# Order of the adjacency blocks in a three-product graph kernel: column 0 in front of row 1

**Profile.** One profiled execution on the slowest core, in us unless ns is written; L12 is line 12 of the kernel. 1 busy time (PEld: TensorE's weight loads), 2 busy tenths in 40 slices (PEclk: granted clock), 3 DMA queues, 4 the chain that ended last, 5 costly groups with the idle time before them and its releaser, 6 DMA issues.

```text
span 1471.7 us, 16482 instructions
## 1 busy us (share of the span) xinstructions
PE 1420.8 (97%) x6884; PEld 478.9 (33%) x6884; DVE 540.5 (37%) x956; ACT 104.2 (7%) x251; POOL 0.2 (0%) x4
## 2 busy tenths in 40 slices
PE   5889999999999999999999999999999999999985
PEld 1223333333333333333333333333333333333322
DVE  6222122221322322334668532343150414141888
ACT  1000000000000000000031110010010000000133
POOL 0000000000000000000000000000000000000000
PEclk9999999999999999999999999999999999999988
DMA  9999999999999999999899999999999999999930
GB/s 378 422 420 422 420 421 421 395 419 369 410 389 368 388 397 378 367 365 363 298 400 420 421 421 411 405 373 363 406 374 366 410 361 418 357 418 359 414 124 29
DMA packets 78553, 554.25 MB, mean 377 GB/s; under 512 B 8720, under 2 KB 10896, under 8 KB 11408
## 3 DMA queue, kind: packets, MB, share of 16 engines
q1 hardware_dynamic: 78480, 553.20, 93.5%
HBM read 551.07 MB, written 2.10 MB: 376 GB/s over the span
## 4 chain that ended last, share of the span: by engine, by line
PE 90%; DMA 5%; DVE 3%; SPq 1%; issue 1%; DVEq 0%
PE acc L693 53%; PE acc L698 34%; DMA raw<-in_blocks 5%; PE ps L744 1%; PE ps L738 1%; PE ps L740 1%; PE ps L720 1%; PE ps L708 1%; DVE zh L612 1%; DVE part L538 0%; DVE part L529 0%; PE ps L750 0%; SPq L377 0%; DVE n L597 0%; DVE n L618 0%
## 5 line engine op out<-in xcount | busy, mean ns | idle before, releaser
L693 PE MATMUL acc<-raw,y 128*64 128x512 f32 x3584 | 781.2, 593 | 0.6 <-DMA raw<-in_blocks 0.6
L698 PE MATMUL acc<-raw,y 128*64 128x512 f32 x2560 | 578.4, 601 | 22.7 <-DMA raw<-in_blocks 22.7
L693 PEld LDWEIGHTS acc<-raw,y 128*64 128x64 f32 x3584 | 255.3, 137 | 499.5 <-issue 498.6
L698 PEld LDWEIGHTS acc<-raw,y 128*64 128x64 f32 x2560 | 179.0, 138 | 387.5 <-issue 353.1
L529 DVE TENSOR_TENSOR part<-acc,part 64x512 f32<-64x512 f32 x200 | 137.0, 685 | 258.8 <-PE acc L698 244.9
L530 DVE COPY part<-acc 64x512 f32<-64x512 f32 x19 | 13.0, 684 | 339.9 <-PE acc L693 335.0
L538 DVE TENSOR_TENSOR part<-acc,part 64x512 f32<-64x512 f32 x192 | 132.8, 692 | 6.6
L547 DVE TENSOR_TENSOR part<-acc,part 128x512 f32<-128x512 f32 x91 | 62.9, 691 | 171.6 <-PE acc L693 171.4
L404 ACT ACTIVATE st<-st 128x4 f32<-128x4 f32 x16 | 3.3, 205 | 700.0 <-DVE st L581 700.0
L412 ACT COPY mt<-ps 64x256 f32<-64x256 f32 x32 | 11.7, 367 | 377.9 <-PE ps L720 374.6
L738 PE MATMUL ps<-part,consts 128*64 128x256 f32 x64 | 11.1, 423 | 17.5 <-DVE n L600 17.5
(11 more groups left out here) (63 smaller groups left out, 288.7 us busy)
## 6 DMA issues: line engine op xcount, KB each, us to landing
raw<-in_blocks SPq DMA_DIRECT2D x523, 1024.0 KB, 10.3
out_x<-x SPq DMA_DIRECT2D x16, 128.0 KB, 1.7
x<-in_x SPq DMA_DIRECT2D x1, 1024.0 KB, 9.1
x<-in_x SPq DMA_DIRECT2D x1, 512.0 KB, 7.1
x<-in_x SPq DMA_DIRECT2D x1, 384.0 KB, 5.0
consts<-in_consts SPq DMA_DIRECT2D x1, 288.0 KB, 3.0
part<-in_staged SPq DMA_DIRECT2D x1, 262.0 KB, 2.8
x<-in_x SPq DMA_DIRECT2D x1, 128.0 KB, 2.3
```

What stands on the lines that cost most here:

```text
L693: last = nc.tensor.matmul(bank[side, :], (y13, y2)[half][:, u["k"], kt, :], moving, start=opens and kt == 0, stop=closes and kt == KT - 1)
L698: last = nc.tensor.matmul(bank[side, :], (y13, y2)[half][:, u["k"], kt, :], moving, start=opens and kt < 2, stop=closes and kt >= KT - 2)
```

**Timings so far.**

- median of 3 runs: 1469.26 us (1469.21 to 1469.35)
- the profiled execution: 1473.48 us, span 1471.7 us
- TensorE (PE) busy: 1420.8 us, 97% of the span
- VectorE (DVE) busy: 540.5 us, 37%
- ScalarE (ACT) busy: 104.2 us, 7%
- block transfers: 523 of 1024 KB, 93.5% of the 16 DMA engines' span
- chain that ended last: PE 90%, DMA 5%, DVE 3%
- mean granted TensorE clock: 0.991

**Task.**

```python
# x: 8192 x 64, adj: 8192 x 8192, float32
h = maximum(layernorm(x), 0)
x = x + (adj @ h) @ weight                       # product 1
h = maximum(layernorm(x), 0)
x = x + L1(h, adj)

def L1(x, adj, ...):
    h = relu(_ggc(x, adj, W1, wih1, whh1, bih1, bhh1))      # product 2
    return relu(_ggc(h, adj, W2, wih2, whh2, bih2, bhh2))   # product 3

def _ggc(x, adj, W, wih, whh, bih, bhh):
    m = adj @ (x @ W)
    gi = m @ wih.T + bih
    gh = x @ whh.T + bhh
    ...                                           # gates r, z and n, then
    return (1.0 - z) * n + z * x
```

**Patch.** The blocks of column 0 below row 1 (`D1` of rows 2 to 15) stand in front of row 1 in the list instead of behind it. As the first use whose operand is known is taken, row 1's blocks are used until the operand of column 0 is there. The later columns keep their place. Two numbers of the planner's model change as well: a block's transfer from 2.53 to 2.49 us, and the time at which the first block can start, from 0 to 8.0 us.

```diff
-US = {"double": 3.46, "single": 1.74, "block": 2.53, ...
+US = {"double": 3.46, "single": 1.74, "block": 2.49, ...
...
-      "update": 0.95, ..., "hop": 0.2, "begin": 9.0}
+      "update": 0.95, ..., "hop": 0.2, "begin": 9.0, "inputs": 8.0}
...
-        self.dma = 0.0
+        self.dma = US["inputs"]
...
         for r in range(NB):
-            todo += [("A1", r, k) for k in range(NB - 1, r - 1, -1)] + [("D1", r, r - 1)] * (r > 0)
-            todo += [("B", r, r)] + [("D1", i, r - 1) for i in range(r + 1, NB) if r]
+            column = [("D1", i, r - 1) for i in range(r + 1, NB) if r]
+            todo += column * (r == 1) + [("A1", r, k) for k in range(NB - 1, r - 1, -1)] + [("D1", r, r - 1)] * (r > 0)
+            todo += [("B", r, r)] + column * (r > 1)
```

More of the change, by code:

```diff
@@ L20 @@
 FIRST = ((15, 16), (12, 15), (8, 12), (0, 8))
-US = {"double": 3.46, "single": 1.74, "block": 2.53, "landing": 2.2, "project": 0.6, "turn": 0.65, "gates": 1.55,
+US = {"double": 3.46, "single": 1.74, "block": 2.49, "landing": 2.2, "project": 0.6, "turn": 0.65, "gates": 1.55,
       "back": 0.45, "flush": 0.75, "norm": 3.6, "root": 0.5, "h": 0.8, "turned": 1.5, "reset": 0.5, "argument": 0.95,
-      "update": 0.95, "keep": 0.95, "tanh": 0.5, "state": 0.95, "y3": 0.5, "halves": 1.0, "hop": 0.2, "begin": 9.0}
+      "update": 0.95, "keep": 0.95, "tanh": 0.5, "state": 0.95, "y3": 0.5, "halves": 1.0, "hop": 0.2, "begin": 9.0, "inputs": 8.0}
 NEVER = 1e9
```

**Effect.** Change in run time: -0.43%.

The changed kernel takes 1463.03 us (median of 6 runs, 1461.76 to 1464.73) against 1469.4 us (1469.21 to 1470.03): a ratio of 0.9957 with a 95% interval of 0.9944 to 0.9969, 6.4 us less.

What follows compares the result with a forecast made beforehand. Transfers were taken to bound the kernel up to about 92 us and again in row 2, TensorE otherwise; row 2 ending near 163 instead of 170.0 us leaves 7 us, kept to the end: 1462.3 us, range 1458.5 to 1467 us.

Steps and rivals of the forecast that it cites:

- gain of 7 us: Whole kernel: row 2 ends near 163 us where it ended at 170.0 us, leaving 7 us.
- The transfers set the pace up to 92 us, TensorE afterwards: First pass: a 1 MB block lands every 2.49 us; past 92 us TensorE waits for no block.
- TensorE needs 3.43 us for a two-product block, 1.72 us for a one-product block: Matmuls: 24.03 us for row 2's 14 one-product blocks, 37.77 us for 11 two-product blocks.
- Column 0 can start when block 20 lands, at 61.8 us: Row 1: counting back from block 32 near 91.7 us, block 20 lands about when column 0's operand is known.
- 8.5 us of idling go in row 1: Row 1's remaining eleven blocks: the lead from column 0 removes 11 x (2.49 - 1.72) = 8.5 us of idling.
- Row 2 becomes bounded by the transfers and ends near 163 us instead of 170.0 us: Row 2: fourteen one-product blocks follow without a column between; block 60 lands at 161.4 us, leaving 7 us.
- The gain stays to the end: After row 2: rounds need 5.15 us of matmuls against 4.98 us of transfers, so the 7 us stay.
- the feared other order of the second pass: Second pass: the planner may order otherwise; 17.5 us of gate waits doubled would give 1480 us; chance of slower 0.04.

**Why the prediction was right.**

It forecast 1462.3 us, in a range of 1458.5 to 1467 us, and a gain of 7 us; the change measured 1463.03 us, 6.4 us less than before. The main cause of the gain is that TensorE no longer idles for transfers in row 1. All times of a place in the program are counted here from the first matmul on the 20th block (61.94 us before, 61.88 us after), since the first two-product blocks can start about there. A long run of 224 two-product matmuls late in the second pass, the landmark, comes 5.79 us earlier (1236.72 instead of 1242.51 us), and the matmuls behind row 2's projection are already 5.79 us earlier (109.77 instead of 115.56 us). So all of it is won before 180 us.

- **The transfers set the pace up to 92 us, TensorE afterwards.** Right. A 5 us window of row 1 held 16 matmuls before and 26 now, at 418 to 423 GB/s in both. The Trainium skill, "DMA: Bandwidth & Descriptors", section "Measured", gives 425 GB/s for one 16 MB load into SBUF, issued through GpSimd's software queue with the pair's other core idle. The trace comes near that figure, with 421 GB/s from 60 to 92 us, though here the loads are of 1 MB, one behind the other on SyncE's hardware queue.
- **TensorE needs 3.43 us for a two-product block, 1.72 us for a one-product block.** Right: column 0's fourteen took 48.07 us, row 1's eleven 18.88 us.
- **Column 0 can start when block 20 lands, at 61.8 us.** Near: the wait for that block ended at 61.83 us, and column 0 began at 65.53 us, behind two uses (3.65 us), that of block 20 itself and the second use of block 16, row 0's diagonal block, which is held.
- **8.5 us of idling go in row 1.** Too large by about 1 us. The sum took eleven blocks at 0.77 us each. The trace before has thirteen uses between 61.94 and 91.83 us, among them that second use of the held block, which needs no transfer and already filled part of the gap: 29.9 - 22.3 = 7.6 us. With the bytes of row 1's last eleven blocks halved in the old order and nothing moved, 7.57 us went. The forecast did not suffer from this, because its gain of 7 us was not worked out from the 8.5 us but from where row 2 ends.
- **Row 2 becomes bounded by the transfers and ends near 163 us instead of 170.0 us.** Right in kind, but row 2 ended 1 us later, which is most of the 1.2 us by which the 7 us exceed the 5.79 us. Row 2's first two-product block started at 163.97 us instead of 170.04 us, behind a wait for its transfer. The sum counted to the landing of block 60, row 2's last one-product block, at 161.4 us; the block waited for is the 61st, the first two-product block behind it, due 2.49 us later at 163.9 us. Counted from the 20th block, 6.0 us are won there, and 0.2 us of them go again because the first two two-product blocks behind the wait take 7.09 us instead of 6.87 us. What the transfers of row 2 take back of the 7.57 us is 1.78 us: halving row 2's transfers in the changed order brought that much, and so did putting column 1 in front of row 2. Both, and the run with row 1's transfers halved, reach the landmark at the same 1234.94 us, so that is what is left when no transfer behind block 20 is waited for. 7.57 - 1.78 = 5.79 us is the gain.
- **The gain stays to the end.** Right. The pieces of the chain behind row 2 follow each other as before: 72 one-product matmuls start at 467.30 us before and at 461.45 us after, 88 of them at 1370.69 and 1364.83 us. TensorE's lists of work in the two programs are the same from the 57th of 624 entries on, in the middle of row 2. So the feared other order of the second pass did not come with one column in front; the waits before the gate matmuls (those of r, z and n) went from 17.5 to 19.7 us, and were 19.2 us with the old order in another execution. The other order did come with every column in front: 1473.01 us, with transfers binding between 822 and 943 us.

The two numbers of the planner's model brought nothing by themselves: with them alone the kernel took 1470.33 us beside 1470.41 us, with the list alone 1463.76 us beside 1469.84 us.

One difference must not be credited to the change: the profiled spans differ by 11.7 us (1471.7 and 1460.0 us), of which the landmark explains 5.85 us; the other half lies behind it, 167.25 us against 161.40 us, where the granted clock was 0.78 to 0.83 before and 1.00 until 1440 us after. The old order was also seen with 163.5 us there, so at least 3.7 us of this is a matter of the execution. The 6.4 us between the medians are 0.6 us more than the landmark's 5.8 us. That the measured time came this near to the forecast is therefore partly luck, as the forecast had no term for this stretch. In the five other runs that took idling away in rows 1 and 2 the median gained 0.1 to 1.1 us more than the landmark as well; whether the new order brings this or the executions do was not settled.

**What to carry to other kernels.**

Where work with a long and work with a short time per transferred byte alternate, moving them does not change the totals; it changes only whether transfers have run ahead by the time the short work needs them. Add up, to each point where an engine must wait, the transfers that have to be complete and the work that can be done by then, and take the larger: here 61 blocks at 2.49 us bound every order with column 0 alone in front (163.97 us in one piece, 163.88 us in two), and only bringing later double-use work ahead of that point, column 1 in front of row 2, took the last 1.8 us (1461.29 us). A reordering that feeds a planner can change a far part of the program: the same step taken for every column made the kernel slower than it had been at first (1473.01 us beside 1470.41 us), with transfers binding in the second pass.

**What the runs showed of the hardware beyond what was expected.**

Executions of one and the same order differ by several microseconds: 1469.02 to 1474.54 us in ten runs of one kernel, the slowest with a mean granted clock of 0.991, the others with 0.995 to 0.998. In the two traces of the old order nearly all of the difference lies late, where TensorE waits for VectorE between uses: they are 0.5 us apart at the landmark and 4.2 us apart at the end. In the profiled execution of the kernel before, an eight-matmul one-product use took 1.89 us at 1391 us and 3.37 us at 1400 us:

```profile
1391.18 1.89 PE acc L698 x8
...
1400.37 3.37 PE acc L698 x8
```

Between the two TensorE was busy for 0.84 of the 3 us from 1396 us on, while the chain ran through VectorE. The mean granted clock was 1.00 up to there, 0.83 from 1400 to 1440 us (0.61 from 1401 to 1404 us, 1.00 from 1404 to 1408 us) and 0.50 from 1460 us to the end, so the engine went back and forth between its two levels, 2.4 and 1.2 GHz. In the changed kernel's profiled execution the chain of that stretch goes through VectorE and hardly through TensorE. What decides in which execution the clock falls early is open; no run here was made for it.
